# Eight filter blocks and four product sets to a step in the product stage of a spectral-filter kernel

## The chip, the cores and the metric

The kernel runs on one core of a Trainium2 chip. Such a core has five engines that run their own instruction streams and meet at semaphores: TensorE (matmuls, from SBUF into PSUM), VectorE (DVE in the rows), ScalarE (ACT), GpSimd (POOL) and SyncE (SP, which issues the DMAs here). The metric is the device time of one launch in microseconds (us), as the median of several runs.

## What is computed

The reference normalizes an image batch `x` of 8 x 128 x 56 x 56, adds a routed window attention with a depthwise convolution, and then adds a spectral filter bank over the tokens (3136 to an image, 128 features each). The part that the change touches is that second one, with the sum over frequencies written out:

```python
def _stu_conv(phi, u, n):                      # phi: (L, K) filters, u: (b, sl, d), n = 8192
    Vf = jnp.fft.rfft(phi, n=n, axis=0)
    Uf_p = jnp.fft.rfft(u, n=n, axis=1)
    Uf_m = jnp.fft.rfft(u * sgn3, n=n, axis=1)
    U_plus = jnp.fft.irfft(Vf[None, :, :, None] * Uf_p[:, :, None, :], n=n, axis=1)[:, :sl]
    U_minus = jnp.fft.irfft(Vf[None, :, :, None] * Uf_m[:, :, None, :], n=n, axis=1)[:, :sl]
    ...
out = jnp.einsum('btkd,k,kde->bte', U_plus, s, Mpp) + jnp.einsum('btkd,k,kde->bte', U_minus, s, Mpm)
```

Four variants of the filter (on all features, the first half, quarter and eighth) are mixed by a hard choice. At each frequency the kernel therefore needs one 128 x 128 filter matrix, made from 16 + 3 small matrices and the filters' spectra, and its product with the spectrum of the tokens.

## The kernel before

Three stages follow each other, with a barrier of all engines between them. The first does attention and the forward transform and writes the spectrum to HBM, and the filter's parts are prepared behind it. The second, `filter_and_product`, generates the filter matrices and multiplies; in the trace its main part runs from 2076 to 3104 us. The third, `inverse_and_store`, reads the products, transforms back and stores.

The main part of the second stage goes over NCH = 50 chunks of FC = 2 coarse frequencies each; the last chunk holds one only (LAST = 1). In every chunk TensorE does four kinds of work:

- **Generate** (L1149): a block is 8 matmuls of bf16, 114 x 128 weights (`ms`) and 64 columns (`vcur`), that fill one PSUM bank. A chunk has 16 blocks of the odd filter and 16 of the even one. Block `blk` goes to bank `2 + blk % 4`, so only four banks serve generation, in rotation.
- **Product** (L1157): a set is 8 matmuls of fp32 in four 32-column tiles of the array, from the evicted filter `gf` and the spectrum `ux` into bank `6 + f`, f being the frequency. Each frequency has four sets for each parity. The trace has two records for each fp32 matmul.
- **Join** (L1129) builds the spectrum of the next chunk from `xin` in banks 0 and 1, and **mix** (L1138) combines the previous chunk's finished products (`yev`) in the same banks.

ScalarE takes the even blocks out of PSUM into `gf` (L1256), VectorE the odd ones (L1317). Both read the whole bank. Before block `blk` is generated, TensorE waits in `generate` until block `blk - 4` has been evicted: for `g_evac1` (ScalarE) where `blk` is even, for `g_evac0` (VectorE) where it is odd. Between their evictions ScalarE also copies the even product out (L1244), and VectorE adds it to the odd product (L1305), each at a fixed place in its own order. Both also copy the joined spectrum (L1240, L1301) and the mixed result (L1250, L1311).

The order is written out by hand. A chunk has two halves: `odd_filter_even_product` generates the odd filter and multiplies with the even one, which was generated in the half before, and `even_filter_odd_product` generates the next chunk's even filter and multiplies with the odd one. Each half has four steps of four blocks and then two sets. GpSimd rearranges the joined spectrum (L1104 to L1108), and SP loads two chunks ahead and stores.

Of the kernel before, what the change touches and what calls it, by code (L numbers as in the profile page):

```python
# [744 lines left out]
def filter_and_product(nc, phi_d, sigma_d, mu_d, mp_d, mm_d, logw_d, gumbel_d, cst, prefix, spec_d, prod_d, lag_d):  # L745


    with ExitStack() as ctx:
# [273 lines left out]
        g_ready, g_evac0, g_evac1, y_ready = map(sem, ("g_ready", "g_evac0", "g_evac1", "y_ready"))  # L1022
# [3 lines left out]
        passed_b, even_ready, even_evac, y_evac = map(sem, ("passed_b", "pe_ready", "pe_evac", "y_evac"))  # L1026
# [8 lines left out]
        def turned(z, f, jl, stream):  # L1035
            at = (z * FC + f) * ITEM + jl * 96 + stream // 2 * 48 + stream % 2 * 16
            return ux[:, at:at + 32]
# [9 lines left out]
        with nc.Block() as block:  # L1047
# [74 lines left out]
            @block.tensor  # L1122
            def _(pe):
                def join_x(ch, z, live=FC):
                    pe.wait_ge(x_in[z], 16 * ch + (32 if z == 0 else 16))
                    for f in range(live):
                        for p in range(4):
                            out = ps[:, f, :].rearrange("p (m b) -> p m b", b=NIMG)[:, :, 2 * p:2 * p + 2]
                            last = nc.tensor.matmul(out, xin[:, z, 4 * f + p, :], join[:, z, f, :], start=True, stop=True)  # L1129
                        last.then_inc(xc_ready, 1)  # L1130

                def mix_parts(ch, live=FC):
                    pe.wait_ge(mix_in[ch % 2], 16 * (ch // 2 + 1))
                    for f in range(live):
                        pe.wait_ge(y_evac, 2 * ch + f + 1)
                        for q in range(NQ):
                            part = slice(q * C, (q + 1) * C)
                            last = nc.tensor.matmul(ps[:, f, part], mix[:, ch % 2, f * NQ + q, :], yev[:, f, part], start=True, stop=True)  # L1138
                        last.then_inc(z_ready, 1)

                def generate(ch, z, odd, blk, first=False):
                    if not (first and odd == 0 and blk < 4):
                        n = 16 * ch + 8 * odd + blk // 2 - 1
                        if blk % 2 == 0:
                            pe.wait_ge(g_evac1, n)
                        else:
                            pe.wait_ge(g_evac0, n)
                    for e in range(8):
                        last = nc.tensor.matmul(ps[:, 2 + blk % 4, 64 * e:64 * e + 64], ms[:, odd, 8 * blk + e, :], vcur[:, z, odd, :],  # L1149
                                                start=True, stop=True)  # L1150
                    last.then_inc(g_ready, 1)

                def product(z, odd, f, i):
                    for c in range(2):
                        for g in range(4):
                            jl = i + 4 * g
                            last = nc.tensor.matmul(ps[32 * g:32 * g + 32, 6 + f, i * C:(i + 1) * C], turned(z, f, jl, 2 * odd + c),  # L1157
                                                    gf[:, odd, f * 2 * JL + 2 * jl + c, :],
                                                    start=(c == 0), stop=(c == 1))
                    return last  # L1160

                def odd_filter_even_product(ch, z, first, final):
                    pe.wait_ge(ux_turned, 5 * ch + 5)
                    for step in range(4):
                        f = step // 2
                        for blk in range(4 * step, 4 * step + 4):
                            generate(ch, z, 1, blk)
                        if step == 0:
                            pe.wait_ge(g_evac0, 16 * ch + 8)
                            pe.wait_ge(g_evac1, 16 * ch + 8)  # L1170
                        if step == 1 and not final:
                            if first:
                                pe.wait_ge(ux_plain0, ch + 1)
                                pe.wait_ge(ux_plain1, ch + 1)
                            else:
                                pe.wait_ge(z_evac0, ch - 1)
                                pe.wait_ge(z_evac1, ch - 1)
                            join_x(ch + 1, 1 - z)
                        if final and f >= LAST:
                            continue  # L1180
                        if step % 2 == 0 and not first:
                            pe.wait_ge(y_evac, 2 * ch + f - 1)
                        for i in range(2 * (step % 2), 2 * (step % 2) + 2):
                            last = product(z, 0, f, i)
                        if step % 2 == 1:
                            last.then_inc(even_ready, 1)
                    if not first:
                        if final:
                            pe.wait_ge(z_evac0, ch - 1)
                            pe.wait_ge(z_evac1, ch - 1)  # L1190
                        else:
                            pe.wait_ge(ux_plain0, ch + 2)
                            pe.wait_ge(ux_plain1, ch + 2)
                        mix_parts(ch - 1)

                def even_filter_odd_product(ch, z, final):
                    if not final:
                        pe.wait_ge(v_ready, ch + 2)
                    for step in range(4):
                        f = step // 2  # L1200
                        if not final:
                            for blk in range(4 * step, 4 * step + 4):
                                generate(ch + 1, 1 - z, 0, blk)
                        if step == 0:
                            pe.wait_ge(g_evac0, 16 * ch + 16)
                            pe.wait_ge(g_evac1, 16 * ch + 16)
                        if final and f >= LAST:
                            continue
                        if step % 2 == 0:
                            pe.wait_ge(even_evac, 2 * ch + f + 1)  # L1210
                        for i in range(2 * (step % 2), 2 * (step % 2) + 2):
                            last = product(z, 1, f, i)
                        if step % 2 == 1:
                            last.then_inc(y_ready, 1)

                def chunk(ch, z, first=False, final=False):
                    odd_filter_even_product(ch, z, first, final)
                    even_filter_odd_product(ch, z, final)

                join_x(0, 0)  # L1220
                pe.wait_ge(v_ready, 1)
                for blk in range(16):
                    generate(0, 0, 0, blk, first=True)
                chunk(0, 0, first=True)
                chunk(1, 1)
                for p in range(1, NCH // 2 - 1):
                    for z in range(2):
                        chunk(2 * p + z, z)
                chunk(NCH - 2, 0)
                chunk(NCH - 1, 1, final=True)  # L1230
                pe.wait_ge(z_evac0, NCH - 1)
                pe.wait_ge(z_evac1, NCH - 1)
                mix_parts(NCH - 1, LAST)
# [260 lines left out]
```

## Time and profile before

| | us |
|---|---|
| median of three runs | 3322.06 |
| lowest and highest | 3320.74 and 3326.9 |
| the profiled execution | 3321.8 |
| its span, from the first to the last instruction | 3320.0 |
| the changed stage in it | from 2076 to 3104 |

The profile is one execution, recorded per instruction. PE stands for TensorE's matmuls and PEld for its weight loads, which run ahead of the matmuls. A row of the timeline has the start in us from the span's start, the time from the first start to the last end of a merged group in us, the engine, the line, the operation, output and input tiles with their shapes, and after an x how many instructions are merged; in square brackets stands the idle time of the engine ahead of it and what ended it ("issue": nothing that the profile shows). A row of the stretches has the stretch, its length, then for each engine its busy time in us with the count of instructions, the granted TensorE clock as a share of the full 2.4 GHz, the share of the DMA engines and their GB/s. A row of the waits has who waited for whom, the time in all, how often, and the longest.

### The profile page before, as it was taken

To read this page: it belongs to the slowest core of one execution; us is meant where nothing else is said; L and a number is where in the kernel's file an instruction comes from. 1 tells how busy PE (TensorE), PEld (TensorE's weight loads), DVE (VectorE), ACT (ScalarE), POOL (GpSimd) and SP (SyncE) were. 2 spreads that over 40 slices of the span, in tenths; PEclk is the share of its full clock that TensorE was granted. 3 is DMA by queue.
4 is the path that set the end of the run, shared out by engine and by line. 5 is a ranking of instruction groups with operands and counts; after the bars stand their busy time and mean duration, and the time that the engine had idled before them with its cause. 6 is when DMAs were issued, how large, how long until landed. Compare 5 with 4: busy or idle time off the path is not lost. (4 is left out here: it accounts for less than half of the span.)

```text
span 3320.0 us, 150314 instructions
## 1 busy us (share of the span) xinstructions
PE 3075.7 (93%) x63836; PEld 2357.6 (71%) x63836; DVE 2258.7 (68%) x4158; ACT 1978.3 (60%) x4218; POOL 862.2 (26%) x2722
## 2 busy tenths in 40 slices
PE   6999999989989989989999957999999999999798
PEld 3765756756747747747657613888888888888697
DVE  4876867867867858768768668666666666666344
ACT  4866866856857848748758646555555555555210
POOL 2632623513504506405316210111111111111000
PEclk9999999999999999999999977999999999999899
DMA  1221221221221222122122172233333333332697
GB/s 36 49 68 57 48 69 55 49 71 50 49 85 38 47 79 47 39 84 49 50 73 49 54 129 51 76 86 86 86 86 86 86 88 91 86 93 80 160 255 237
DMA packets 209763, 261.51 MB, mean 79 GB/s; under 512 B 28585, under 2 KB 187637, under 8 KB 200635
## 3 DMA queue, kind: packets, MB, share of 16 engines
q1 hardware_dynamic: 209083, 251.77, 27.8%
q8 instruction: 509, 8.34, 1.1%
q14 instruction: 171, 1.40, 0.2%
HBM read 122.23 MB, written 78.08 MB: 60 GB/s over the span
## 5 line engine op out<-in xcount | busy, mean ns | idle before, releaser
L1317 DVE COPY gf<-psb 128x512 f32<-128x512 f32 x800 | 515.7, 686 | 322.7 <-PE psb L1149 313.9
L578 ACT ACTIVATE shared<-ps,nmax 128x256 f32<-128x256 f32 x1568 | 614.4, 474 | 183.6 <-DVE nmax L661 183.6
L1256 ACT ACTIVATE gf<-psb 128x512 f32<-128x512 f32 x800 | 435.1, 595 | 442.1 <-PE psb L1149 441.8
L661 DVE TENSOR_REDUCE nmax<-ps 128x2 f32<-128x512 f32 x784 | 505.1, 685 | 167.9 <-PE ps L412 167.3
L335 POOL COPY ksel<-kT 128x64 f32 x1568 | 316.2, 243 | 658.5 <-DVE kT L692 629.7
L1149 PEld LDWEIGHTS psb<-vcur,ms 114*128 114x128 bf16 x12800 | 401.1, 98 | 77.8 <-issue 75.9
L1149 PE MATMUL psb<-vcur,ms 114*128 114x64 bf16 x12800 | 444.9, 193 | 7.8 <-issue 7.6
L424 PE MATMUL ps<-ident,shared 128*128 128x128 f32 x3136 | 438.5, 284 | 6.2 <-ACT probT L587 5.3
L424 PEld LDWEIGHTS ps<-ident,shared 128*128 128x128 f32 x3136 | 343.8, 143 | 140.5 <-issue 133.3
L347 POOL COPY vsel<-vtok 64x256 f32 x784 | 324.7, 439 | 429.9 <-PE ps L440 425.5
L587 ACT ACTIVATE probT<-ps 128x512 f32<-128x512 f32 x784 | 431.2, 618 | 3.2 <-PE ps L424 3.2
L1157 PE MATMUL psb<-gf,ux 128*32 128x128 f32 x12672 | 431.5, 276 | 1.2 <-issue 1.1
L412 PE MATMUL ps<-ksel,shared 32*128 32x256 f32 x3136 | 369.3, 435 | 24.6 <-DVE vtok L707 12.4
L1157 PEld LDWEIGHTS psb<-gf,ux 128*32 128x32 f32 x12672 | 323.5, 109 | 26.2 <-issue 2.3
L674 DVE SCALAR_TENSOR_TENSOR xn<-vpad,lw,xn 128x448 f32<-128x448 f32 x448 | 283.5, 633 | 4.0
L440 PE MATMUL ps<-probT,vsel 128*32 128x64 f32 x12544 | 261.0, 222 | 1.3 <-issue 0.6
L440 PE MATMUL ps<-probT,spar 128*32 128x64 f32 x12544 | 254.2, 219 | 4.8 <-issue 3.9
L412 PEld LDWEIGHTS ps<-ksel,shared 32*128 32x128 f32 x3136 | 201.9, 186 | 71.6 <-issue 30.9
L1104 POOL COPY ux<-ux 128x512 f32<-128x512 f32 x50 | 30.7, 613 | 821.6 <-DVE ux L1301 821.6
L440 PEld LDWEIGHTS ps<-probT,vsel 128*32 128x32 f32 x12544 | 195.7, 109 | 67.6 <-issue 66.9
L678 DVE RECIPROCAL rinv<-ps 128x64 f32<-128x64 f32 x392 | 215.0, 549 | 15.8 <-PE ps L440 15.5
L440 PEld LDWEIGHTS ps<-probT,spar 128*32 128x32 f32 x12544 | 209.1, 110 | 7.2 <-issue 6.9
(131 smaller groups left out, 3662.2 us busy)
## 6 DMA issues: line engine op xcount, KB each, us to landing
vsel<-vtok SPq DMA_DIRECT2D x784, 64.0 KB, 1.9
spectrum_scratch<-shared SPq DMA_DIRECT2D x32, 792.0 KB
product_scratch<-zst SPq DMA_DIRECT2D x99, 256.0 KB, 3.3
xin<-spectrum_scratch SPq DMA_DIRECT2D x49, 512.0 KB, 5.4
mix<-const_part_join_dram SPq DMA_DIRECT2D x49, 512.0 KB, 5.0
yin<-product_scratch SPq DMA_DIRECT2D x48, 384.0 KB
xs<-in_x_dram SPq DMA_DIRECT2D x8, 1568.0 KB, 6.7
x_scratch<-xs SPq DMA_DIRECT2D x8, 1568.0 KB, 5.3
```

The costliest lines, as they stand in the source:

```text
L335: last = nc.gpsimd.tensor_copy(ksel[:, u, j * WT:(j + 1) * WT], kT[:, bass.ds(n * WT, WT)])
L347: last = nc.gpsimd.tensor_copy(vsel[0:WT, u, j // 2].rearrange("p e c -> p (e c)"), vtok[:, bass.ds(routed[j], 1)].rearrange("p a e c -> p ...
L412: nc.tensor.matmul(ps[:, hp, 0:TOPK * WT], qz[rows, w].rearrange("p s t -> p (s t)"), ksel[rows, w % NBUF, :], start=True, stop=True).then ...
L424: last = nc.tensor.transpose(ps[:, 4 + a, (2 * h + kt) * C:(2 * h + kt + 1) * C], prob[:, w % 2, 2 * a + h, kt * C:(kt + 1) * C], ident[:])
L440: last = nc.tensor.matmul(ps[rows, 6 + w % 2, total * WT:(total + 1) * WT], spar[:, eo, :] if total else vsel[:, u, kt, eo, rows], probT[: ...
L578: nc.scalar.activation(prob[:, w % 2, hp, :], ps[:, hp, 0:TOPK * WT], ACT.Exp, bias=nmax[:, w % 2, hp:hp + 1]).then_inc(exp_done, 1)
L587: nc.scalar.activation(probT[:, w % 2, 2 * a:2 * a + 2].rearrange("p a b c -> p (a b c)"), ps[:, 4 + a, :], ACT.Copy).then_inc(t_evac1 if ...
L661: nc.vector.tensor_reduce(nmax[:, w % 2, 2 * a:2 * a + 2], ps[:, 2 * a:2 * a + 2, 0:TOPK * WT], AX.X, ALU.max, negate=True).then_inc(max_d ...
L1149: last = nc.tensor.matmul(ps[:, 2 + blk % 4, 64 * e:64 * e + 64], ms[:, odd, 8 * blk + e, :], vcur[:, z, odd, :], start=True, stop=True)
L1157: last = nc.tensor.matmul(ps[32 * g:32 * g + 32, 6 + f, i * C:(i + 1) * C], turned(z, f, jl, 2 * odd + c), gf[:, odd, f * 2 * JL + 2 * jl ...
L1256: nc.scalar.activation(dst, src, ACT.Copy).then_inc(g_evac1, 1)
L1317: nc.vector.tensor_copy(dst, src).then_inc(g_evac0, 1)
```

## The change

In each half the loop over four steps becomes a loop over the two frequencies of the chunk. A step now is eight blocks and then all four sets of one frequency. The join stands behind the first eight blocks of the odd half. The orders of ScalarE, VectorE, GpSimd and SP are untouched, as are all counts of semaphores; only where TensorE waits for them in its order moves.

```diff
                 def odd_filter_even_product(ch, z, first, final):
                     pe.wait_ge(ux_turned, 5 * ch + 5)
-                    for step in range(4):
-                        f = step // 2
-                        for blk in range(4 * step, 4 * step + 4):
+                    for f in range(2):
+                        for blk in range(8 * f, 8 * f + 8):
                             generate(ch, z, 1, blk)
-                        if step == 0:
+                        if f == 0:
                             pe.wait_ge(g_evac0, 16 * ch + 8)
                             pe.wait_ge(g_evac1, 16 * ch + 8)
-                        if step == 1 and not final:
+                        if f == 0 and not final:
...
                             join_x(ch + 1, 1 - z)
                         if final and f >= LAST:
                             continue
-                        if step % 2 == 0 and not first:
+                        if not first:
                             pe.wait_ge(y_evac, 2 * ch + f - 1)
-                        for i in range(2 * (step % 2), 2 * (step % 2) + 2):
+                        for i in range(4):
                             last = product(z, 0, f, i)
-                        if step % 2 == 1:
-                            last.then_inc(even_ready, 1)
+                        last.then_inc(even_ready, 1)
```

`even_filter_odd_product` is changed in the same way, with its wait for `even_evac` ahead of the four sets.

The first place is the odd half of one chunk on TensorE: `psb<-vcur,ms` is generation, `psb<-gf,ux` the product, `psb<-join,xin` the join, `psb<-yev,mix` the mixing. Before:

```order
2512 L1149 MATMUL psb<-vcur,ms 128x64 x32
2513 L1157 MATMUL psb<-gf,ux 32x128 x16
2514 L1149 MATMUL psb<-vcur,ms 128x64 x32
2515 L1129 MATMUL psb<-join,xin 128x64x2 x8
2516 L1157 MATMUL psb<-gf,ux 32x128 x16
2517 L1149 MATMUL psb<-vcur,ms 128x64 x32
2518 L1157 MATMUL psb<-gf,ux 32x128 x16
2519 L1149 MATMUL psb<-vcur,ms 128x64 x32
2520 L1157 MATMUL psb<-gf,ux 32x128 x16
2521 L1138 MATMUL psb<-yev,mix 128x128 x8
```

And the same half after the change:

```order
2488 L1149 MATMUL psb<-vcur,ms 128x64 x64
2489 L1129 MATMUL psb<-join,xin 128x64x2 x8
2490 L1157 MATMUL psb<-gf,ux 32x128 x32
2491 L1149 MATMUL psb<-vcur,ms 128x64 x64
2492 L1157 MATMUL psb<-gf,ux 32x128 x32
2493 L1138 MATMUL psb<-yev,mix 128x128 x8
```

The product that stood between the two generations of a pair has moved behind the second, so four changes of kind between generation and product become two.

The second place is TensorE at blocks 2 to 5 of an odd half, with the semaphores that it waits for. Before, blocks 2 and 3, the product and block 4:

```order
5139 L1149 MATMUL psb<-vcur,ms 128x64 [waits g_evac1]
5140 L1149 MATMUL psb<-vcur,ms 128x64 x7
5141 L1149 MATMUL psb<-vcur,ms 128x64 [waits g_evac0]
5142 L1149 MATMUL psb<-vcur,ms 128x64 x7
5143 L1157 MATMUL psb<-gf,ux 32x128 [waits y_evac,g_evac1,g_evac0]
5144 L1157 MATMUL psb<-gf,ux 32x128 x15
5145 L1149 MATMUL psb<-vcur,ms 128x64 [waits g_evac1]
5146 L1149 MATMUL psb<-vcur,ms 128x64 x7
```

And after, blocks 3 and 4 and the first matmul of block 5:

```order
5128 L1149 MATMUL psb<-vcur,ms 128x64 [waits g_evac0]
5129 L1149 MATMUL psb<-vcur,ms 128x64 x7
5130 L1149 MATMUL psb<-vcur,ms 128x64 [waits g_evac1]
5131 L1149 MATMUL psb<-vcur,ms 128x64 x7
5132 L1149 MATMUL psb<-vcur,ms 128x64 [waits g_evac0]
```

Block 4's wait for ScalarE's eviction of block 0 now stands right behind block 3, where sixteen product matmuls stood between them.

## Rows read from the trace of the kernel before

**Rows 1.** The page's first part: busy us, share of the span, instructions.
```profile
PE 3075.7 (93%) x63836; PEld 2357.6 (71%) x63836; DVE 2258.7 (68%) x4158; ACT 1978.3 (60%) x4218; POOL 862.2 (26%) x2722
```

**Rows 2.** The stretches: the changed stage as a whole.
```profile
2076.00:3104.00 1028.00, 1013.03 (x27064) 905.59 (x27064) 638.50 (x998) 538.17 (x999) 138.52 (x298) 1.00 0.30 84
```

**Rows 3.** The timeline of TensorE's matmuls in part of one chunk.
```profile
2203.55 1.11 PE L1149 MATMUL psb<-vcur,ms 114*128 114x64 bf16 x32
2204.59 1.08 PE L1157 MATMUL psb<-gf,ux 128*32 128x128 f32 x32
2205.60 1.11 PE L1149 MATMUL psb<-vcur,ms 114*128 114x64 bf16 x32
...
2207.65 1.11 PE L1149 MATMUL psb<-vcur,ms 114*128 114x64 bf16 x32
2208.59 2.03 PE L1129 MATMUL psb<-join,xin 128*128 128x128 f32 x16
...
2217.55 1.10 PE L1149 MATMUL psb<-vcur,ms 114*128 114x64 bf16 x32
```

**Rows 4.** The timeline of TensorE's weight loads, same chunk.
```profile
2205.60 0.99 PEld L1149 LDWEIGHTS psb<-vcur,ms 114*128 114x128 bf16 x32 [0.20 <-issue]
...
2208.57 1.87 PEld L1129 LDWEIGHTS psb<-join,xin 128*128 128x128 f32 x16
```

**Rows 5.** The waits of the weight loads, from 2100 to 3080 us.
```profile
PEld psb L1149 <- issue: 73.5, 338, 2.2
...
PEld psb L1149 <- ACT gf L1256: 0.2, 1, 0.2
```

**Rows 6.** The timeline of TensorE in the last chunk.
```profile
3093.37 2.43 PE L1149 MATMUL psb<-vcur,ms 114*128 114x64 bf16 x64
...
3095.61 1.87 PEld L1138 LDWEIGHTS psb<-yev,mix 128*128 128x128 f32 x16
...
3097.60 1.96 PE L1157 MATMUL psb<-gf,ux 128*32 128x128 f32 x64
```

**Rows 7.** Stretches of that eight-block run, of the weight loads alone.
```profile
3093.36:3094.45 1.09, 0.99 (x32) 1.00 0.00 0
3094.45:3094.78 0.33, 0.29 (x8) 1.00 0.00 0
3094.78:3095.38 0.60, 0.52 (x16) 1.00 0.00 0
3095.38:3095.61 0.23, 0.22 (x9) 1.00 0.36 71
```

**Rows 8.** The timeline of ScalarE and VectorE beside that run.
```profile
3093.81 1.09 ACT L1256 ACTIVATE gf<-psb 128x512 f32<-128x512 f32 x2 [0.96 <-PE psb L1149]
3094.05 2.48 DVE L1317 COPY gf<-psb 128x512 f32<-128x512 f32 x4 [0.76 <-PE psb L1149]
```

**Rows 9.** The timeline of ScalarE and VectorE beside rows 3.
```profile
2204.23 1.29 DVE L1317 COPY gf<-psb 128x512 f32<-128x512 f32 x2 [0.17 <-PE psb L1149]
...
2206.11 1.09 ACT L1256 ACTIVATE gf<-psb 128x512 f32<-128x512 f32 x2 [1.02 <-PE psb L1149]
2206.35 1.29 DVE L1317 COPY gf<-psb 128x512 f32<-128x512 f32 x2 [0.83 <-PE psb L1149]
...
2218.05 1.09 ACT L1256 ACTIVATE gf<-psb 128x512 f32<-128x512 f32 x2 [2.90 <-PE psb L1149]
```

**Rows 10.** The timeline: a load of `xin`, and the join that reads it.
```profile
2203.04 0.70 SPq L1056 DMA_DIRECT2D xin<-spectrum_scratch  x1
...
2228.74 2.03 PE L1129 MATMUL psb<-join,xin 128*128 128x128 f32 x16
```

**Rows 11.** The timeline at the stage's start: first join, VectorE's copies.
```profile
2075.76 3.78 PE L1129 MATMUL psb<-join,xin 128*128 128x128 f32 x16 [17.23 <-DMA join<-const_join_dram]
...
2081.29 5.47 DVE L1317 COPY gf<-psb 128x512 f32<-128x512 f32 x9 [0.16 <-PE psb L1149]
```

**Rows 12.** The stretches: the first three microseconds of the stage.
```profile
2076.00:2079.00 3.00, 3.00 (x15) 3.00 (x16) 0.00 (x0) 0.60 (x1) 0.00 (x0) 0.50 0.82 323
```

More of the change, by code:

```diff
@@ L1198, in even_filter_odd_product @@
                         pe.wait_ge(v_ready, ch + 2)
-                    for step in range(4):
-                        f = step // 2
+                    for f in range(2):
                         if not final:
-                            for blk in range(4 * step, 4 * step + 4):
+                            for blk in range(8 * f, 8 * f + 8):
                                 generate(ch + 1, 1 - z, 0, blk)
-                        if step == 0:
+                        if f == 0:
                             pe.wait_ge(g_evac0, 16 * ch + 16)
@@ L1208, in even_filter_odd_product @@
                             continue
-                        if step % 2 == 0:
-                            pe.wait_ge(even_evac, 2 * ch + f + 1)
-                        for i in range(2 * (step % 2), 2 * (step % 2) + 2):
+                        pe.wait_ge(even_evac, 2 * ch + f + 1)
+                        for i in range(4):
                             last = product(z, 1, f, i)
-                        if step % 2 == 1:
-                            last.then_inc(y_ready, 1)
+                        last.then_inc(y_ready, 1)
                 def chunk(ch, z, first=False, final=False):
```

## The prediction

> **What bounds the kernel now.** I read three views, in this order. The page's busy shares and its forty slices say which engine is full, the stretches by stage say where the changed code lies, and the timeline by engine says what one step costs and what stands behind each wait.
>
> TensorE's matmuls are busy for 93% of the span [rows 1]. The changed stage runs from 2076 to 3104 us. There matmuls are busy 1013.03 of 1028 us at the full granted clock, 1.00, with VectorE at 638.50 us and ScalarE at 538.17 us [rows 2]. So a microsecond saved or lost in TensorE's order is a microsecond of the kernel, until VectorE or ScalarE is the one that TensorE waits for. The stage behind it starts once this one has ended and runs the same instructions; I carry it over unchanged.
>
> One step of the stage is 32 generating matmuls (four blocks) and then two product sets (32 records). In the timeline a generation starts at 2203.55, its product at 2204.59, the next generation at 2205.60 and the one behind that at 2207.65 [rows 3]. A step is thus 2.05 us: 1.04 for the generation, 1.01 for the product. Generation followed by a join, not by a product, takes less: 2207.65 to 2208.59, 0.94. Of the weight loads, the product's first comes 0.12 us later than the join's does in the same place (1.04 against 0.92, from 2203.55 to 2204.59 and from 2207.65 to 2208.57) [rows 3, 4]. And ahead of a generation that follows a product the loads sit idle for 0.20 us with no releaser but issue; that wait stands 338 times in the stage for 73.5 us in all [rows 4, 5]. Changing from one kind of matmul to the other costs something in both directions, and this is what a longer step saves.
>
> **What a longer step costs.** Blocks are generated into four PSUM banks in rotation. With four blocks to a step each bank is emptied while the product runs, and TensorE waits for VectorE or ScalarE in this stage once, 0.2 us [rows 5]. With eight in a row, block 4 needs the bank of block 0 at once. The trace has this very case: in the last chunk the products of the absent second frequency are left out, so eight blocks are generated in a row at full clock. That run's loads start at 3093.36 and those of the mixing behind it at 3095.61: 2.25 us [rows 6, 7]. The cut by stretches shows where it stops. 32 loads fill 3093.36 to 3094.45, then 8 loads take until 3094.78, then 16 until 3095.38, and 8 more with the first of the mixing until 3095.61 [rows 7]. Four blocks alone need 0.92 us up to the join's load, so eight without a stop would need about 1.85, and the stops cost about 0.40 us. They fit the evictions: ScalarE begins block 0 at 3093.81 and VectorE block 1 at 3094.05 [rows 8]. ScalarE's pair takes 1.09 us and VectorE's 1.29 [rows 9], so VectorE is through with block 3 at about 3094.05 + 1.29 = 3095.34, and block 7 may use that bank at about 3095.38.
>
> **The change part by part.** *Four product sets in a row.* The last chunk has this too, 64 records in 1.96 us against 1.08 for 32 [rows 3, 6]: the second half adds 0.88. *Eight blocks in a row.* The run's matmuls take 2.43 us against 1.11 for 32: the second half adds 1.32, its stops included. A step of before that is folded into its neighbour so becomes 1.32 + 0.88 = 2.20 us in place of 2.05, a loss of 0.15 us. As a second way: 2.25 + 0.12 (the change to a product, which that run lacks) + 1.01 + 0.88 = 4.26 against two steps at 4.10, a loss of 0.16. In it the saved changes are worth about 0.24 us and the stops cost 0.39. I take 0.15.
>
> *How often.* Chunks 0 to 48 lose four such places each, two in each half, and the last chunk one (its other run is eight long already): 49 x 4 + 1 = 197. 197 x 0.15 = 29.6 us.
>
> *A later start of the evictions in the first run of each half.* ScalarE and VectorE usually begin 0.45 and 0.68 us after the generation's first matmul (3093.81 and 3094.05 after 3093.37 in the last chunk's run; VectorE at 2204.23 after 2203.55). In a half's first step they begin later: 2206.11 and 2206.35 after 2205.60, which is 0.51 and 0.75, and ScalarE at 2218.05 after 2217.55, which is 0.50 [rows 3, 6, 8, 9]. There these engines have a second semaphore to pass first. In a four-block step this is hidden by the product. In an eight-block run the banks come back that much later, so 0.06 us goes to TensorE. It happens in two runs of each chunk, leaving out the first odd half and the last even one: 98 x 0.06 = 5.9 us. The bounds are 0 and, were it counted for all runs, 12 us.
>
> *The join* stood behind the second four blocks with a product ahead of it, and stands behind eight now. It starts about one product earlier in its chunk. Its input is issued at 2203.04 and is read only by the join behind the next one, at 2228.74, 25 us on [rows 10]; the two copies of its result run while TensorE does a double product of 1.89. Cost nothing; if that cover were gone, a copy of some 0.6 us (half of a pair's 1.29 or 1.09) would show once a chunk. *Other evictions* keep their places in the order of VectorE and ScalarE: each is behind the second eviction of a run, past the one that block 7 waits for. Per half-chunk run VectorE has four evictions (about 2.5) and at most one addition of about the length of a copy, 0.65, for more than 4.2 us of TensorE, so it enters each run with nothing owed. Cost nothing. *Waits that move:* the one for all even filters now stands in front of the join in place of the first product, a full phase after it was met; the one for yev stands behind eight blocks. Nothing is queued behind them that could be late. SP's and POOL's queues keep their order.
>
> *Sum.* 29.6 + 5.9 = 35.5 us. The profiled execution took 3321.8 us around its span of 3320.0, within 0.3 us of the median, 3322.06. 3321.8 + 35.5 = 3357.3 us, 1.1% slower.
>
> A rule of the Trainium skill that argues for the change is weighed here. Rows show 0.12 us on the way into a product and 0.20 us of idle loads on the way out [rows 4]. The Trainium skill, "TensorEngine Tiling (Array Packing)", section Key Properties, says that changing the tiling mode drains TensorE, and the products use 32-column tiles while generation uses the whole width. By that rule alone the 197 saved pairs would bring 197 x 0.24 = 47 us; the trace agrees that the change of kind costs, and says as well that the stops cost more. The same page's section PSUM Bottleneck warns that evacuation may become the bound, which is what the last chunk's run shows.
>
> **The rivals.** *Saved changes without stops* (faster): if TensorE found each bank free at block 4, a folded step would be 0.92 + 0.88 = 1.80 us, 0.25 less than 2.05: 3321.8 - 49 = 3273 us. It decides if a bank comes back within the 0.93 us that four blocks take. Against it: 0.45 to the start of the eviction and half of ScalarE's 1.09 for it are already 0.99 [rows 8, 9]. 4%. *A break-even*, near 3322: about 0.15 us less of stops per run, if the last chunk's run is an unlucky one. VectorE's two copies alone end 1.97 us into the run, which leaves little room. 3%.
>
> *VectorE sets the pace throughout* (slower still). The sixteen blocks generated in a row at the stage's start show it: VectorE's nine copies in 5.47 us, 0.61 for each pair of blocks [rows 11]. Eight blocks at that pace take 2.43 us in place of 2.25: 197 x 0.18 = 35 us more, 3392. It decides if VectorE enters a run with copies owed, which the count above excludes unless its extras grow. 7%.
>
> *The clock falls* (slower). Stops of some tenths of a microsecond now come in every run. The granted clock was 0.50 before the join at the stage's start, after 17.23 us of waiting, and that join took 3.78 us against 2.03 at 1.00 [rows 3, 11, 12]. If a tenth of the stage ran so, 103 us would become about 190: 3357 + 89 = 3446. Against it: the eight-block run itself went at 1.00 [rows 7]. The Trainium skill, "TensorE: Matmul & The Clock Gate", section "A second HAM failure mode: psum-queue depth-cycling", tells of a kernel that cycled its PSUM banks, idled briefly between groups and saw its clock go up and down. 2%.
>
> That the change does not do what it says is excluded by the order of instructions.
>
> **How the numbers follow.** The forecast's case, stops of the kind seen, has 84%. Its net cost per folded step lies between 0.09 (a tenth less of stops than read, nothing for the late starts: 3340) and 0.19 with the late starts in half of the runs and a rounding in each start (3321.8 + 37.4 + 12 = 3371). I set the range to 3338 to 3373 us. A measurement of this kernel can tell about 0.2% from no change, 6.6 us. Faster 0.05 (the first rival and some of the second), within it 0.02, slower 0.93.
>
> **What would show each step.** Right, if the changed profile has runs of 64 generating loads of about 2.25 us up to a join, 2.36 up to a product, the first of a half some 0.06 longer, with new idle time of the loads put down to ScalarE and VectorE; products of 64 records from load to next generation in 1.89; 0.20 us issue waits ahead of generation about half as often as 338; a chunk at about 20.15 + 0.72 = 20.9 us; a clock of 1.00. Wrong, if the runs are 1.85 us long (banks came free in time), 2.4 or more (VectorE is behind), or if the difference lies outside 2076 to 3140 us.

## The result and the profile after

The changed kernel takes 3359.97 us in the median of six runs (3354.78 to 3360.61) against 3320.89 us for the kernel before (six runs, 3316.61 to 3326.9). The ratio is 1.0113, with a 95% interval from 1.0100 to 1.0126: slower, by 39 us. The forecast was 3357 us.

The profiled execution took 3360.61 us, 38.8 more than the one of before. The page's first part of the changed kernel, to be read beside [rows 1]:

```profile
PE 3105.5 (92%) x63836; PEld 2390.5 (71%) x63836; DVE 2241.7 (67%) x4158; ACT 1979.2 (59%) x4218; POOL 865.6 (26%) x2722
```

And the changed stage from its first generation to its last mixing (columns as in [rows 2]), first before and then after:

```profile
2079.12:3100.42 1021.30, 1008.78 (x27042) 901.51 (x27041) 638.50 (x998) 536.98 (x997) 138.52 (x298) 1.00 0.29 84
2083.58:3143.07 1059.49, 1037.92 (x27042) 935.80 (x27042) 620.63 (x998) 534.50 (x997) 139.03 (x298) 1.00 0.29 81
```

The same 27042 matmul records now take 1059.5 us where they took 1021.3. Of the 38.8 us, 38.2 lie in that stage. The granted clock is 1.00 in both to two decimals, so the clock is not the main cause, though it has a small part (below).

The timeline of the changed kernel over three runs of eight blocks:

```profile
2210.57 2.31 PEld L1149 LDWEIGHTS psb<-vcur,ms 114*128 114x128 bf16 x64 [0.20 <-issue]
...
2212.94 1.69 PEld L1157 LDWEIGHTS psb<-gf,ux 128*32 128x32 f32 x64
...
2214.82 0.99 PEld L1149 LDWEIGHTS psb<-vcur,ms 114*128 114x128 bf16 x32 [0.20 <-issue]
2214.83 2.50 PE L1149 MATMUL psb<-vcur,ms 114*128 114x64 bf16 x64
2215.33 2.27 ACT L1251 ACTIVATE gf<-psb 128x512 f32<-128x512 f32 x4 [2.05 <-PE psb L1149]
2215.57 1.29 DVE L1312 COPY gf<-psb 128x512 f32<-128x512 f32 x2 [1.24 <-PE psb L1149]
2215.98 1.22 PEld L1149 LDWEIGHTS psb<-vcur,ms 114*128 114x128 bf16 x32 [0.17 <-ACT gf L1251]
...
2217.14 1.87 PEld L1129 LDWEIGHTS psb<-join,xin 128*128 128x128 f32 x16
...
2221.01 2.43 PE L1149 MATMUL psb<-vcur,ms 114*128 114x64 bf16 x64
...
2221.45 1.09 ACT L1251 ACTIVATE gf<-psb 128x512 f32<-128x512 f32 x2 [2.52 <-PE psb L1149]
```

The first run goes from 2210.57 to 2212.94, 2.37 us up to a product, and four product sets from there to 2214.82, 1.88. That is 4.25 for what two steps did in 4.10 [rows 3]. The second run is the first of an odd half. ScalarE begins 0.50 us behind the first matmul there, where it begins 0.44 behind it at 2221.01, and the loads of block 4 sit idle for 0.17 until ScalarE's eviction is done. It ends at the join, at 2217.14: 2.32 us, against 2.25 for the model run of [rows 6, 7].

The waits of TensorE's loads in the changed kernel, from 2100 to 3080 us (columns as in [rows 5]):

```profile
PEld psb L1149 <- issue: 40.2, 146, 2.4
PEld psb L1149 <- ACT gf L1251: 15.8, 92, 0.4
PEld psb L1138 <- issue: 9.1, 46, 0.2
...
PEld psb L1149 <- DVE gf L1312: 1.2, 2, 0.8
```

The waits with no releaser ahead of a generation have fallen from 338 to 146, and 92 waits for ScalarE have come, two in each chunk. The other stops leave the loads idle for less than 0.15 us each; they are not listed as waits and show only in a run's length. Over all runs of the stage, from the start of a run's loads to the start of the next kind's, the medians are: 2.363 us up to a product (100 runs), 2.312 up to a join (48), and 2.529 up to a product where the run stands behind the mixing (48). They are within 0.01 of what can be added up: 2.244 us for the run of [rows 6, 7], 0.120 for the change to a product, 0.066 for a late start, and 0.097 behind the mixing, where the loads begin that much earlier (four blocks there took 1.137 us in place of 1.040 in the kernel before).

The clock has a part too. After some of the long waits it fell to 0.50, the lower of its two levels. Here are such a wait of the changed kernel and the join behind it, and two stretches, the first from the changed kernel and the second the only one of the kernel before:

```profile
2281.22 0.31 PE L1149 MATMUL psb<-vcur,ms 114*128 114x64 bf16 x5 [1.43 <-issue]
2281.46 3.56 PE L1129 MATMUL psb<-join,xin 128*128 128x128 f32 x16
```

```profile
2281.70:2285.10 3.40, 3.40 (x20) 3.17 (x23) 0.60 (x2) 0.60 (x1) 0.00 (x0) 0.50 0.02 5
2251.80:2255.20 3.40, 3.40 (x33) 3.11 (x35) 0.90 (x2) 0.60 (x1) 0.00 (x0) 0.50 0.02 5
```

The changed kernel has three such stretches between 2095 and 3060 us (at 2281.7, 2517.2 and 3049.7), each behind a long wait with no releaser. The joins and products in them take 4.7 us more than their medians, against 1.6 us in the kernel before.

### The profile page after: what moved, and what is told of

Read it like the earlier page. It is cut to its first block and busy times, and to the rows that moved or that the text cites. A ratio compares the mean times of both kernels' runs of the same rounds, so it can differ in the third digit from the quotient of the medians.

```text
span 3358.8 us, 150314 instructions
## 1 busy us (share of the span) xinstructions
PE 3105.5 (92%) x63836; PEld 2390.5 (71%) x63836; DVE 2241.7 (67%) x4158; ACT 1979.2 (59%) x4218; POOL 865.6 (26%) x2722
## 3 DMA queue, kind: packets, MB, share of 16 engines
q8 instruction: 509, 8.34, 1.1%
## 5 line engine op out<-in xcount | busy, mean ns | idle before, releaser
L1251 ACT ACTIVATE gf<-psb 128x512 f32<-128x512 f32 x800 | 445.1, 603 | 477.9 <-PE psb L1149 476.8
L1149 PE MATMUL psb<-vcur,ms 114*128 114x64 bf16 x12800 | 488.0, 194 | 18.2 <-issue 12.0
L1149 PEld LDWEIGHTS psb<-vcur,ms 114*128 114x128 bf16 x12800 | 421.7, 98 | 95.8 <-issue 42.4
L1157 PE MATMUL psb<-gf,ux 128*32 128x128 f32 x12672 | 388.1, 275 | 0.0
L1157 PEld LDWEIGHTS psb<-gf,ux 128*32 128x32 f32 x12672 | 334.8, 110 | 14.1 <-issue 0.7
```

Of the source, the lines that this page charges most:

```text
L1251: nc.scalar.activation(dst, src, ACT.Copy).then_inc(g_evac1, 1)
```

## The experiments

The kernels ran on three chips, whose medians for the kernel before were 3311.02, 3323.70 and 3321.49 us. Ratios are to the kernel before on the same chip; they are estimated from the single runs and can differ by 0.1% from the quotient of two medians. Where a sum of run lengths is given, each run of matmuls in the stage counts with the median length of its kind in that trace, so that rare long waits drop out. By that measure the stage takes 1002.5 us before and 1037.1 after.

### Are the stops the return of the banks?

The eviction halved, in the changed kernel and in the kernel before (together with a clearing of `gf` by GpSimd ahead of the stage). Both kernels so leave half of the filter out of the products:

```diff
-            return (gf[:, odd, :, 8 * blk:8 * blk + 8],
-                    ps[:, 2 + blk % 4, :].rearrange("p (e q) -> p q e", e=8))
+            return (gf[:, odd, :, 8 * blk:8 * blk + 4],
+                    ps[:, 2 + blk % 4, 0:256].rearrange("p (e q) -> p q e", e=4))
```

> The changed kernel, but each eviction of a filter block (ScalarE and VectorE) takes only the first 256 of its 512 columns; the other half of the filter is left at zero, by one clearing of gf ahead of the stage. So half of the filter is left out of the products. Theory (TensorE stops because a bank comes back 1.10 us after its generation began, and four blocks take 0.93): with evictions of some 0.35 to 0.4 us a bank is back after about 0.9 us, the runs of 64 loads shrink from 2.36 to about 1.97 us up to a product, and the time falls by 197 x 0.39 + 5.9 = 83 us, to about 3277 us, below the kernel before. Rival (long runs are slow by themselves, whatever the evictions take): runs stay at 2.36 and the time at about 3360.

> The kernel before with the same halved evictions and clearing, half of the filter left out: the control. Theory: in four-block steps no bank is waited for, so nothing changes: 3321 us, within 0.3% of the kernel before. Rival (halved evictions help everywhere, by less traffic at SBUF or PSUM): clearly below 3310.

Measured: 3293.49 us and 0.995 (0.9934 to 0.9967) for the changed kernel so, 3320.20 us and 1.0028 (1.0017 to 1.0039) for the control, one of whose eight runs took 10309.61 us. The changed order, slower by 1.1% with whole evictions, is faster by 0.8% with halved ones. TensorE's matmuls in the changed kernel with halved evictions:

```profile
2214.45 2.04 PE L1153 MATMUL psb<-vcur,ms 114*128 114x64 bf16 x64
2216.42 1.96 PE L1161 MATMUL psb<-gf,ux 128*32 128x128 f32 x64
2218.31 2.05 PE L1142 MATMUL psb<-yev,mix 128*128 128x128 f32 x16
```

The run is 1.97 us long, as the theory had it, with 2.36 before: the stops of 0.39 us are gone, and matmuls and their order are the same. So the stops are the time of the evictions. The control's steps stayed at 2.05. The time fell less than expected, to 3293 and not 3277, for three reasons that the traces show. The clearing kept TensorE waiting 4.8 us longer at the stage's start in both kernels. The stalls told of below were 28.9 us here against 20.8. And the late start of a half's first run still cost 0.06 us: such a run took 1.915 us up to the join, where 0.919 for four blocks and 0.934 for four more make 1.853.

### What does a change of kind cost?

The kernel before, with twice as many steps:

```diff
-                    for step in range(4):
-                        f = step // 2
-                        for blk in range(4 * step, 4 * step + 4):
+                    for step in range(8):
+                        f = step // 4
+                        for blk in range(2 * step, 2 * step + 2):
                             generate(ch, z, 1, blk)
...
-                        for i in range(2 * (step % 2), 2 * (step % 2) + 2):
+                        for i in range(step % 4, step % 4 + 1):
                             last = product(z, 0, f, i)
```

> The kernel before with sixteen steps to a chunk in place of eight: two blocks generated, then one product set. The computation is whole. Theory (each pair of changes between generation and product costs 0.24 us of TensorE): 49 x 8 + 2 = 394 more pairs, 3321 + 95 = 3416 us, and a step of 1.15 us. Rival (the changes cost next to nothing and a longer step saves nothing): 3321 us.

Measured: 3400.01 us, 1.0275 (1.0258 to 1.0293), 89 us more. The timeline of its matmuls:

```profile
2205.11 0.64 PE L1149 MATMUL psb<-vcur,ms 114*128 114x64 bf16 x16
2205.68 0.64 PE L1157 MATMUL psb<-gf,ux 128*32 128x128 f32 x16
2206.26 0.64 PE L1149 MATMUL psb<-vcur,ms 114*128 114x64 bf16 x16
2206.83 0.65 PE L1157 MATMUL psb<-gf,ux 128*32 128x128 f32 x16
```

A step of two blocks and one set is 1.15 us (2205.11 to 2206.26), so two of them are 2.30 where one step of four blocks took 2.05: about 0.24 us for the added pair of changes. 394 x 0.24 is 95, where 89 were measured; the stalls told of below were 8.2 us in place of 17.0, which is of the size of the rest.

### Where does the late start come from?

The changed kernel, ScalarE and VectorE without their extra wait at the start of a half:

```diff
                 def odd_filter(ch, z, first, final):
-                    if not first:
-                        act.wait_ge(y_ready, 2 * ch)
                     for step in range(4):
...
-                    if not final:
-                        act.wait_ge(even_ready, 2 * ch + 2)
```

> The changed kernel without the wait for y_ready or pe_ready that ScalarE and VectorE have ahead of a half's first eviction (TensorE's order holds the dependence anyway: g_ready of the block comes behind those products). Theory (that second semaphore makes the first evictions of a half 0.06 us late and the run 0.06 longer): ScalarE's start falls from 0.50 to 0.44 us behind the first matmul, the run before the join from 2.31 to 2.25, the time from 3360 to 3354. Rival (the late start comes from the place, behind another kind of work): unchanged, 0.50 and 3360.

Measured: 3350.51 us, 1.0122 (1.0105 to 1.0139). The changed kernel itself did not run on that chip, and the ratio is no lower than its 1.0113 elsewhere, so 6 us can't be told from the times. The timelines tell it. Matmuls first:

```profile
2205.80 2.43 PE L1149 MATMUL psb<-vcur,ms 114*128 114x64 bf16 x64
2208.11 2.02 PE L1129 MATMUL psb<-join,xin 128*128 128x128 f32 x16
...
2218.09 2.42 PE L1149 MATMUL psb<-vcur,ms 114*128 114x64 bf16 x64
```

ScalarE beside them:

```profile
2206.25 2.26 ACT L1251 ACTIVATE gf<-psb 128x512 f32<-128x512 f32 x4 [1.99 <-PE psb L1149]
...
2218.52 1.09 ACT L1251 ACTIVATE gf<-psb 128x512 f32<-128x512 f32 x2 [3.57 <-PE psb L1149]
```

ScalarE starts 0.45 and 0.43 us behind the first matmul where it took 0.50, and the first run of a half lost 0.07 us (2.43 busy in place of 2.50; median 2.246 up to the join, in place of 2.312). The run lengths of the stage add up to 6.3 us less than in the changed kernel, as 98 x 0.066 has it. The second semaphore was the cause, in both halves.

### One half alone, and two orders that hide the return

> The changed kernel once more, beside the three others on one chip. Both theories: 1.011 times the kernel before.

Measured: 3370.45 us, 1.0135 (1.0115 to 1.0155), a little more than expected, with the same median run lengths as in the first trace of the changed kernel to 0.001 us. What differs are the stalls: 22.3 us in place of 20.8, and five stretches at a clock of 0.50 in place of three.

`odd_half_only` takes the changed loop for the odd half and keeps the old one for the even half.

> Only the odd half in long steps, the even half as before. Theory (each folded step costs 0.15 us wherever it stands, and 0.06 more for the late start in the half's first run): 99 x 0.15 + 49 x 0.06 = 17.8 us over the kernel before, ratio 1.0054, the join's cover bringing nothing. Rival (one half, the one with the join or the one with the mixing, carries the loss): 1.000 or 1.011.

Measured: 3326.32 us, 1.0005 (0.9996 to 1.0014). By the time alone the rival had won. The timeline of its matmuls says something else:

```profile
2212.20 1.11 PE L1149 MATMUL psb<-vcur,ms 114*128 114x64 bf16 x32
2213.24 1.08 PE L1157 MATMUL psb<-gf,ux 128*32 128x128 f32 x32
2214.25 2.50 PE L1149 MATMUL psb<-vcur,ms 114*128 114x64 bf16 x64
2216.59 2.03 PE L1129 MATMUL psb<-join,xin 128*128 128x128 f32 x16
2218.55 1.96 PE L1157 MATMUL psb<-gf,ux 128*32 128x128 f32 x64
2220.44 2.43 PE L1149 MATMUL psb<-vcur,ms 114*128 114x64 bf16 x64
```

The odd half has the long runs at their full price, 2.50 and 2.43. So 18 us were lost there as expected, and about as much was won somewhere else. That is the question of the last experiments.

`join_between` takes the first eight blocks of each half apart again, with the join or the mixing between them instead of a product:

```diff
+                    for blk in range(4):
+                        generate(ch, z, 1, blk)
...
+                        join_x(ch + 1, 1 - z)
+                    for blk in range(4, 8):
+                        generate(ch, z, 1, blk)
...
+                    for i in range(4):
+                        last = product(z, 0, 0, i)
```

> The first pair of each half as one step of eight blocks and four sets, but with the join (odd half) or the mixing (even half) between its two fours of blocks; the second pairs as before, in steps of four. Theory (the saved change of kind is worth 0.24 to 0.26 us, and 1.8 us of other matmuls between the fours let the banks come back, so that no stop arises): 49 x 0.505 = 25 us under the kernel before, ratio 0.9926. Rival (something other than the banks costs in long steps): no gain, 1.000 or more.

Measured: 3294.45 us, 0.9908 (0.9892 to 0.9925): 29 us less, slightly more than expected. The run lengths add up to 24.0 us less than before, as expected, and the stalls told of below fell from 17.0 to 4.5 us. Generation, join and generation run without a stop, and four sets follow:

```profile
2215.33 1.11 PE L1149 MATMUL psb<-vcur,ms 114*128 114x64 bf16 x32
2216.27 2.03 PE L1129 MATMUL psb<-join,xin 128*128 128x128 f32 x16
2218.14 1.10 PE L1149 MATMUL psb<-vcur,ms 114*128 114x64 bf16 x32
2219.17 1.95 PE L1157 MATMUL psb<-gf,ux 128*32 128x128 f32 x64
```

`six_banks` makes the second pairs long as well, and uses banks 0 and 1 for two of their blocks:

```diff
+        BANK = [2, 3, 4, 5, 2, 3, 4, 5, 2, 3, 4, 5, 0, 1, 2, 3]
+        PREV = [-2, -1, -6, -5, 0, 1, 2, 3, 4, 5, 6, 7, None, None, 8, 9]
...
-                    ps[:, 2 + blk % 4, :].rearrange("p (e q) -> p q e", e=8))
+                    ps[:, BANK[blk], :].rearrange("p (e q) -> p q e", e=8))
```

`PREV` names the block whose eviction frees the bank (a negative number counts back into the filter before); blocks 12 and 13 wait for the copies of the join or the mixing, and the next join or mixing for the evictions of those two.

> As join_between, and the second pairs too as steps of eight blocks and four sets, in which blocks 12 and 13 go to banks 0 and 1, free there between a join and a mixing. So no block waits for a bank that was filled less than six blocks before. Theory: four saved pairs of changes to a chunk, 49 x (0.505 + 0.488) = 49 us under the kernel before, up to 10 us given back in the 0.3 to 2.5 us waits of TensorE that nothing in the profile releases, which grew in the kernel with halved evictions: ratio 0.985 to 0.989. Rival: stops remain, VectorE falling behind: about join_between's time or more.

Measured: 3283.00 us, 0.9871 (0.9854 to 0.9889), 41 us less, inside the expected range. Its matmuls:

```profile
2217.08 2.04 PE L1157 MATMUL psb<-vcur,ms 114*128 114x64 bf16 x64
2219.05 1.95 PE L1165 MATMUL psb<-gf,ux 128*32 128x128 f32 x64
```

Eight blocks now take 1.97 us up to a product with whole evictions, the same as with halved ones over four banks. Either a shorter eviction or more banks takes the stop away; together they show it to be the wait for a bank.

### The waits that no instruction releases

The kernel before has a few long waits of TensorE with "issue" as their releaser. Here is one in its timeline, with the stretches around it:

```profile
2251.06 0.22 PE L1149 MATMUL psb<-vcur,ms 114*128 114x64 bf16 x2 [1.59 <-issue]
2251.06 0.10 PEld L1149 LDWEIGHTS psb<-vcur,ms 114*128 114x128 bf16 x1 [1.68 <-issue]
```

```profile
2247.00:2249.20 2.20, 2.20 (x76) 1.95 (x73) 1.98 (x4) 1.29 (x3) 0.00 (x0) 1.00 1.03 296
2249.20:2251.20 2.00, 0.41 (x13) 0.32 (x9) 0.59 (x1) 0.75 (x2) 0.00 (x0) 1.00 0.03 6
```

Right ahead of the wait the DMA engines were full (share 1.03, 296 GB/s): a chunk's store, its mixing table and the next but one chunk's `xin` are issued within about 2 us. I then read the instruction packets of the trace (16 KB each on queue 8, one about every 4.6 us in this stage) against all stalls, from 2090 to 3060 us. A stall here is a place where two weight loads in a row start more than 0.37 us apart. "Late" packets are those that started 2.3 to 2.9 us before the end of a stall; the shares are those of the data packets in the 2.5 us ahead of a packet's start.

```
kernel             stalls   us in all   late packets, share ahead   other packets, share ahead
before                 17      17.0          15, 1.02                   187, 0.24
after                  17      20.8          13, 0.94                   181, 0.23
after_again            19      22.3          15, 0.88                   177, 0.22
half_evict_before      15      15.7          14, 1.02                   188, 0.25
half_evict_after       20      28.9          16, 1.02                   192, 0.21
two_block_steps        10       8.2           9, 1.05                   177, 0.25
odd_half_only           4       2.1           3, 1.02                   199, 0.29
join_between            6       4.5           6, 0.97                   202, 0.27
six_banks              30      22.1          26, 1.00                   186, 0.17
```

Not every stall is such a wait. Of the 17 of the changed kernel three (1.9 us) are put down to ScalarE or VectorE, and three more (1.7 us) are weight loads at a clock of 0.50; the kernel before has one of the latter (0.6 us).

By chance, a window of 0.6 us in every 4.6 would hold about one stall in eight; it holds 15 of 17. So TensorE seems to wait for instructions that come behind the chunk's burst of data, and how many chunks meet that varies with the order. That the packets of queue 8 are TensorE's is inferred too: the page counts 509 of them with 8.34 MB in the whole span, some 65 bytes for each of TensorE's 127672 records. `odd_half_only` had nearly none of these stalls: it won 15 us by that against the kernel before, and lost 17 to 18 by its steps. To test the burst as the cause I parted it in the four kernels that matter:

```diff
                         sp.wait_ge(xc_ready, 2 * ch + 2)
+                        sp.wait_ge(g_ready, 32 * ch + 24)
                         load(ch + 2, (z + 1) % 2)
                         store(ch - 1)
+                        sp.wait_ge(g_ready, 32 * ch + 44)
                         load_mix(ch + 1)
```

> The kernel before, with SP's loads of a chunk parted in time: the load of xin and join waits for block 8 of the odd filter (g_ready), the load of mix for block 12 of the even one, so that they no longer follow the store within 2 us. Found since the last runs: the TensorE waits with no releaser (17 of over 0.37 us in the kernel before, 17.0 us in all, from 2090 to 3060 us) nearly all end 2.5 to 2.7 us after the start of a 16 KB instruction packet ahead of which the DMA engines were fully busy for 2.5 us (15 packets at a share of 1.02, 187 others at 0.24). Theory (the burst of 1.66 MB holds up TensorE's instructions): without the burst these waits fall under 5 us in all, and the time by 12 to 16 us, ratio 0.995 to 0.9965. Rival (the waits have another cause, the place in the program): unchanged.

> The changed kernel with the same parted loads. Theory: its waits without releaser (17, 20.8 us) fall under 5 us too; against before_spread only the steps differ, 197 x 0.149 + 98 x 0.066 = 35.8 us, ratio of the two 1.0108. Rival: 20 us of waits stay.

> The odd half alone in long steps, with parted loads. It had only 2.1 us of those waits, against 17.0 in the kernel before, which hid what its steps cost. Theory: with the waits gone from both, the steps show: 99 x 0.149 + 49 x 0.066 = 18 us over before_spread, ratio of the two 1.0054. Rival (the odd half costs nothing in long steps): 1.000.

> six_banks with parted loads. It had 30 such waits, 22.1 us. Theory: they fall under 6 us, the time by 16 us against six_banks: ratio to the kernel before 0.9825. Rival: 0.987 as without the parting.

Measured: before_spread 3304.27 us, 0.9954 (0.9941 to 0.9968); after_spread 3344.11 us, 1.0077 (1.0062 to 1.0092); odd_half_spread 3325.03 us, 1.0012 (1.0003 to 1.0021); six_banks_spread 3268.70 us, 0.9852 (0.9837 to 0.9867).

SP's issues in before_spread show what was parted:

```profile
2231.45 0.36 SPq L1056 DMA_DIRECT2D xin<-spectrum_scratch  x1
2231.85 0.58 SPq L1057 DMA_DIRECT2D join<-const_join_dram  x1
2244.25 0.99 SPq L1063 DMA_DIRECT2D product_scratch<-zst  x2
2245.39 0.44 SPq L1051 DMA_DIRECT2D mix<-const_part_join_dram  x1
```

Only `xin` and `join` moved: `xin` is issued 7.6 us behind the store, where it was 1.5 to 2.5 us. The mixing table still follows the store. That was enough. Its waits of the weight loads, over 2100 to 3050 us:

```profile
PEld psb L1151 <- issue: 66.2, 334, 0.2
PEld psb L1140 <- issue: 9.3, 47, 0.2
```

None is longer than 0.2 us, where the kernel before had 2.2; there are no stalls of over 0.37 us in place of 17, and no stretch at a clock of 0.50 between 2095 and 3060 us. The median fell by 17 us, as much as the stalls had cost. With this out of the way the steps can be read from the times. Against before_spread, the changed kernel so parted takes 39.8 us more (3344.11 - 3304.27, ratio 1.0121, expected 1.0108; 3.4 us of stalls were left in it). The two profiled executions are 35.4 us apart (3340.64 - 3305.24), where 35.8 was expected, and the stages in their traces 36.4 us (1040.7 and 1004.3). One half alone takes 20.8 us more (1.0063, expected 1.0054). The loss of the one half is about half the loss of both, and the rival that the odd half costs nothing has fallen: the intervals of odd_half_spread and before_spread lie apart.

six_banks_spread is the best version, 53 us under the kernel before and 35.6 under before_spread, but it missed its expectation of 0.9825: 8.5 us of stalls were left, not under 6, and its median is 14 us below that of six_banks, not 16. Why stalls stay in it is open.

## Why the prediction was right

- **The bound.** TensorE was the bound and stayed it: 38 us more in the stage, 39 in the time.
- **The folded step, 0.15 us each.** Four product sets from their start to the next generation were put at 1.89 us and take 1.88; eight blocks up to a product were put at 2.37 (2.25 + 0.12) and take 2.36. By the medians a folded step costs 0.145 to 0.149 us, 28.9 us in all for 197. The model was one run in the last chunk, and it held to 0.01 us for the medians of all kinds of run.
- **The stops and the saved changes.** Their split, 0.39 and 0.24, was read from differences of starts. Both parts are now measured by themselves: halved evictions take 0.39 off a run, and an added pair of changes costs 0.24 to 0.25. The Trainium skill, "TensorEngine Tiling (Array Packing)", section Key Properties, has TensorE drain where the tiling mode changes. The trace agrees as to the cost; that it is a drain no run here shows.
- **The late start, 0.06 us in 98 runs.** It was 0.066, and it came from the second semaphore, as put. All of it reached TensorE. The runs behind the mixing, at 2.529 us, pass the 2.4 us that the prediction named as the sign of VectorE being behind. They are no such sign: their loads start 0.10 us early, and the wait listed in them is for ScalarE.
- **What costs nothing.** VectorE and ScalarE entered the runs with nothing owed, and the join's move cost nothing of its own.
- **The sum.** 35.5 was forecast and 38.8 came in the profiled executions. The steps account for 28.9 + 6.5 = 35.4 (34.6 in the traces, as the first run of the stage cost nothing). The missing 3 to 4 us lie in the stalls and what follows them. The long waits themselves are about as long in both traces; the stretches at a clock of 0.50 behind them cost 4.7 us in place of 1.6. This is the one term the prediction did not have. The row it quoted hinted at it: 338 waits of 0.20 us would be 67.6 us, not 73.5, with none as long as 2.2. It kept the long waits silently at their old size, and that they stayed so was luck: in the kernel with one half changed the stalls moved by 15 us, nearly as much as what that kernel's steps cost.
- **Two slips** changed nothing. The run at the stage's start, from which the pace of VectorE was read, has twenty blocks, not sixteen. And the upper bound of 3371 us adds 12 us of late starts, the price for all runs, where its words say half of them.
- **The rivals.** Stops that are absent are what the halved evictions and the six banks show, 1.97 us a run; the forecast had 1.85 plus the 0.12 of the change. VectorE did not set the pace: the runs kept their lengths, and only two waits for it are listed, 1.2 us in all. The clock fell, but not as this rival has it. Banks were cycled all the time, with stops that cost 0.1 to 0.2 us, and from 2520.7 to 3049.6 us the granted clock was 1.00; between 2095 and 3060 us it went to 0.50 only behind three of the long waits. The Trainium skill, "TensorE: Matmul & The Clock Gate", section "A second HAM failure mode: psum-queue depth-cycling", describes a clock that goes up and down with short idle times between groups. The short stops of this trace did not do that.

The listing of new idle time put down to both engines came only in part: 92 waits for ScalarE and two for VectorE stand there, and the other stops, being shorter, hide in the length of the runs.

## What to carry to other kernels

A longer step on TensorE saves one pair of changes between kinds of matmul, and costs a stop as soon as a run is longer than its PSUM banks can be emptied: compare the time to fill all banks in the rotation (0.93 us here) with the time from the first matmul of a block to the end of its eviction (1.05 us and a little). Both can be had, if other work of the same kind of tile, or banks that are idle at that time, stand in the gap. Look for the rare place where the kernel already does the new thing, as the last chunk here: it priced the change to a hundredth of a microsecond. And before a half percent is believed, count the waits with no releaser in both traces, and look at the granted clock behind them.

## What was not expected

TensorE seems to wait for its own instructions. The stage reads one packet of 16 KB about every 4.6 us. Where such a packet starts behind 2.5 us of fully busy DMA engines, TensorE can stand still for 0.4 to 2.5 us, and mostly goes on 2.4 to 2.7 us after the packet's start. Most of these waits stand at the same places of the program in two executions of the changed kernel (they begin at 2196.6, 2279.6 and 2429.7 us in one trace and at 2206.5, 2289.5 and 2439.7 in the other), so a median does not average them out. The stalls were 17 us in the kernel before, and between 2 and 29 us in kernels that differ only in TensorE's order, its banks or the size of the evictions. Issuing the loads of `xin` and `join` 5 to 6 us later in each chunk brought 0.46% by itself. That the burst is behind these waits is shown for the kernel before, where they went with it; that it acts through the instruction packets is inferred from their timing. What decides in a given chunk whether TensorE stalls was not settled: 38 other packets of the kernel before also had a share of over 0.8 ahead of them and led to no stall.
